# Ten tables loaded as 125 partitions of eight consecutive rows, one DMA each, issued right behind the first index load

## The chip, the cores and the metric

One core of one Trainium2 chip runs the whole program. The metric is the device time of one execution in microseconds. Before the change, three runs gave 389.63, 387.07 and 392.48, median 389.63.

## The reference, cut to what matters

A recommendation model for 2048 samples: 26 embedding look-ups, all pairwise dot products of the 27 vectors (26 embeddings and one dense vector of 128), then three dense layers.

```python
e = jnp.stack([tbl_0[ids[:, 0]], ..., tbl_25[ids[:, 25]]], axis=1)     # (2048, 26, 128)
T = jnp.concatenate([r_dense[:, None, :], e], axis=1)                  # N = 27
Z = jnp.einsum('bnd,bmd->bnm', T, T)[:, iu0, iu1]                      # upper triangle, 351 values
h = jnp.concatenate([Z, r_dense], axis=1)                              # 479
h = jnp.maximum(h @ W_top1 + b_top1, 0.0)                              # 512
h = jnp.maximum(h @ W_top2 + b_top2, 0.0)                              # 256
y = h @ W_top3
```

Ten of the tables have 1000 rows, all others 1250 or more.

## The kernel before

The 2048 samples are worked off in eight passes of 256 (two tiles, k = 0 and 1, of 128). Two ways lead from a table to the transposed embedding `xt` that the dot products read:

- Sixteen features per tile are gathered by GpSimd, one indirect DMA per feature (L390). GpSimd issues 16 for tile 0 and 16 for tile 1 of each pass and waits only for the tile's index block, `idx_ready[k]`. TensorE then transposes them in five groups, "turns" g = 0 to 4 (L669; a group is four features, the first has the dense vector and three gathered ones, the last has one), and ScalarE copies each group out (L537).
- The ten tables of 1000 rows (`TABLED`) are kept on chip as a high and a low part in `table`. A look-up is then 16 matmuls of a one-hot matrix against eight chunks of the table (L680), and ScalarE copies the result (L548). VectorE makes a one-hot by comparing the wide indices `ids_wide` with the row number `row_of` (L439).

To fill `table`, SyncE loads pieces into four staging slots of [128, 1024] (`stage`: all of `zs` and three parts of `zb`). There are 13 pieces: ten tables, `w2`, and two halves of `w1`. ScalarE rounds each piece to the high part (`piece_to_hi`, L590), VectorE subtracts to get the low part (`piece_to_lo`, L473, both inputs in SBUF). Piece n + 4 is loaded once piece n has been split. A table is stored with row 128c + p in chunk c of partition p, which takes two DMAs: 896 rows over 128 partitions and seven chunks (L291), and the last 104 rows in the eighth chunk (L294).

SyncE's order at the start is fixed by hand: index block and dense block of tile 0, three wide index rows, index and dense block of tile 1, two wide index rows, and then the 13 pieces, of which some are followed by one more wide index row. Only behind the last piece and two small loads comes `next_tile(0, 0)`: the index block of pass 1, tile 0 (L262), on which GpSimd's 33rd gather waits. Every DMA of SyncE is in one queue.

VectorE's order in pass 0 is: one-hot t, then low part of table t, for t = 0 to 2; low part t, then one-hot t, for t = 3 to 9; the low parts of the last three pieces; then the first one-hots of pass 1 between copies of dot products (L425). In pass 0 TensorE makes five look-ups, the turns of tile 0, five look-ups, four turns of tile 1, the first dot products (L692), turn 4, and the other dot products. Pass 1 begins with turns 0 and 1, look-up 0, turns 2 and 3, look-up 1, turn 4, and eight look-ups. Passes 1 to 6 are a loop that also carries the dense layers (L698 to L700) of the pass before.

Of the kernel before, what the change touches and what calls it, by code (L numbers as in the profile page):

```python
# [26 lines left out]
F32 = mybir.dt.float32  # L27
# [7 lines left out]
P = 128  # L35
# [18 lines left out]
def dlrm_tower(nc, dense, ids, ids_rows, tables, w1, w2, b2, w3, out):  # L54
# [19 lines left out]
    ZROWS = HALF + COLS  # L74
    GT = P // GROUP
    TC = STAGE // P
    ROWS = [tables[f].shape[0] for f in TABLED]
    SLOTS = NT // 2

    ids_t = ids.rearrange("(t p) f -> t p f", p=P)  # L80
# [39 lines left out]
    with ExitStack() as ctx:  # L120
# [6 lines left out]
        def sem(name):  # L127
            return ctx.enter_context(nc.semaphore(name))
# [46 lines left out]
        consts_zero = sem("consts_zero")  # L175
        consts_made = sem("consts_made")
        zps_zero = sem("zps_zero")
        stage_zero = sem("stage_zero")
        stage_loaded = [sem(f"stage_loaded{h}") for h in range(len(stage))]
        piece_hi = sem("piece_hi")  # L180
        piece_lo = sem("piece_lo")
# [75 lines left out]

        @block.sync
        def _(sp):
            def load_tile(i, k):  # L260
                t = TILES * i + k
                sp.dma_start(idx[:, k, :], ids_t[bass.ds(t, 1), :, :].rearrange("a p f -> p (a f)")  # L262
                             ).then_inc(idx_ready[k], 16)
                sp.dma_start(emb[:, k, 0, :], dense_t[bass.ds(t, 1), :, :].rearrange("a p d -> p (a d)")
                             ).then_inc(dense_ready[k], 16)

            def load_ids_wide(i, t):

                done = NT * i + t - SLOTS + 1
                if not isinstance(done, int) or done > 0:  # L270
                    sp.wait_ge(onehot_made, done)
                    sp.sem_inc(sp_passed, 1)
                sp.dma_start(ids_wide[:, t % SLOTS, :],
                             ids_rows[t:t + 1, bass.ds(i * NS, NS)].to_broadcast([P, NS])
                             ).then_inc(ids_wide_loaded[t % SLOTS], 16)

            load_tile(0, 0)
            for t in range(BUFS):
                load_ids_wide(0, t)
            load_tile(0, 1)  # L280
            for t in range(BUFS, SLOTS):
                load_ids_wide(0, t)
            sp.wait_ge(stage_zero, len(stage))
            for n, (kind, x) in enumerate(PIECES):
                if piece_before(n) is not None:
                    sp.wait_ge(piece_lo, piece_before(n) + 1)
                loaded, to = stage_loaded[STAGE_OF[n]], stage[STAGE_OF[n]]
                if kind == "table":
                    full, rows = ROWS[x] // P, tables[TABLED[x]]
                    view = to.rearrange("p (c d) -> p c d", d=P)  # L290
                    sp.dma_start(view[:, 0:full, :], rows[0:full * P, :].rearrange("(c p) d -> p c d", p=P)  # L291
                                 ).then_inc(loaded, 16)
                    if ROWS[x] > full * P:
                        sp.dma_start(view[0:ROWS[x] - full * P, full, :], rows[full * P:ROWS[x], :]  # L294
                                     ).then_inc(loaded, 16)
                elif kind == "w2":
                    sp.dma_start(to.rearrange("p (c o) -> p c o", o=H2), w2.rearrange("(c p) o -> p c o", p=P)
                                 ).then_inc(loaded, 16)
                else:
                    sp.dma_start(to.rearrange("p (c o) -> p c o", o=H1), w1[:, x:x + WPC, :]  # L300
                                 ).then_inc(loaded, 16)
                if len(stage) <= n < len(stage) + NT - SLOTS:
                    load_ids_wide(0, n - len(stage) + SLOTS)

            sp.dma_start(w3s[:], w3).then_inc(small_loaded, 16)
            sp.dma_start(b2s[:], b2).then_inc(small_loaded, 16)

            def bounce_out(i, writes):

                for e in range(2):  # L310
                    sp.wait_ge(z_taken[e], ZU * i + ZU)
                    sp.sem_inc(sp_passed, 1)
                if not (isinstance(i, int) and i == 0):
                    sp.wait_ge(bounce_read, 16 * READS * i)
                    sp.sem_inc(sp_passed, 1)
                write_bounce(sp, writes, bounce_written)

            def bounce_in(i, reads):
                sp.wait_ge(bounce_written, written_before(i + 1))
                sp.sem_inc(sp_passed, 1)  # L320
                if i_is(i, PASSES - 1):
                    sp.wait_ge(pool_written, 16 * POOL_WRITES)
                if isinstance(i, int) and i == 0:
                    sp.wait_ge(bias_step, 1)
                else:
                    sp.wait_ge(zs_lo_made, i)
                read_bounce(sp, i, reads, bounce_read)

            def next_tile(i, k):

                sp.wait_ge(ring_full, fill_number(i, ("turn", k, TG - 1)) + 1)
                sp.sem_inc(sp_passed, 1)
                load_tile(i + 1, k)

            def one_pass(i):
                for t in range(SLOTS, SLOTS + BUFS):
                    load_ids_wide(i, t)
                bounce_out(i - 1, WRITE)
                next_tile(i, 0)
                for t in range(SLOTS + BUFS, NT):  # L340
                    load_ids_wide(i, t)
                bounce_in(i - 1, READ)
                for t in range(SLOTS):
                    load_ids_wide(i + 1, t)
                next_tile(i, 1)

            next_tile(0, 0)
            for t in range(SLOTS):
                load_ids_wide(1, t)
            next_tile(0, 1)  # L350
            one_pass(1)
            with sp.Fori(2, PASSES - 1) as i:
                one_pass(i)
            for t in range(SLOTS, SLOTS + BUFS):
                load_ids_wide(PASSES - 1, t)
            bounce_out(PASSES - 2, WRITE)
            for t in range(SLOTS + BUFS, NT):
                load_ids_wide(PASSES - 1, t)
            bounce_in(PASSES - 2, READ)

            bounce_out(PASSES - 1, WRITE[:-POOL_WRITES])
            bounce_in(PASSES - 1, READ[:-POOL_READS])
            sp.wait_ge(bounce_read, read_before(PASSES))
            sp.wait_ge(pool_read, 16 * POOL_READS)

        def piece_dmas(kind, x):
            return 2 if kind == "table" and ROWS[x] % P else 1

        def piece_loaded(n):
            return 16 * sum(piece_dmas(*PIECES[x]) for x in range(n + 1) if STAGE_OF[x] == STAGE_OF[n])  # L370

        def piece_split(kind, x):
            if kind == "table":
# [7 lines left out]
        def _(pool):  # L381
# [11 lines left out]
                        ).then_inc(gathered[k][g], 16)  # L393

            nc.gpsimd.memset(ident[:], 0.0).then_inc(consts_zero, 1)
            nc.gpsimd.iota(row_of_int[:], pattern=[[P, TC]], base=0, channel_multiplier=1).then_inc(consts_made, 1)
            pool.wait_ge(consts_zero, 1)
            nc.gpsimd.affine_select(out=ident[:], in_=ident[:], compare_op=ALU.not_equal, fill=1.0, base=0,
                                    pattern=[[-1, P]], channel_multiplier=1).then_inc(consts_made, 1)
# [31 lines left out]
        def _(dve):  # L431
# [38 lines left out]
            def piece_to_lo(n):  # L470
                hi, lo = piece_split(*PIECES[n])
                dve.wait_ge(piece_hi, n + 1)
                nc.vector.tensor_tensor(lo, stage[STAGE_OF[n]], hi.bitcast(F32), ALU.subtract).then_inc(piece_lo, 1)  # L473

            def one_pass(i, mlp, last):
                for t in range(BUFS, NT):
# [31 lines left out]

            for e in range(2):
                nc.vector.memset(zps[e][HALF // 2:HALF, :, :], 0.0).then_inc(zps_zero, 1)  # L510
            for piece in stage:
                nc.vector.memset(piece[:, min(ROWS) // P * P:], 0.0).then_inc(stage_zero, 1)

            dve.wait_ge(consts_made, 2)
            nc.vector.tensor_copy(row_of[:], row_of_int[:]).then_inc(rows_made, 1)
            dve.wait_ge(rows_made, 1)
            for t in range(BUFS):
                make_onehot(0, t)
                piece_to_lo(t)
            one_pass(0, mlp=False, last=False)  # L520
            with dve.Fori(LAG, PASSES - 1) as i:
                one_pass(i, mlp=True, last=False)
# [7 lines left out]
        def _(act):  # L530
# [56 lines left out]

            def piece_to_hi(n):
                act.wait_ge(stage_loaded[STAGE_OF[n]], piece_loaded(n))
                nc.scalar.copy(piece_split(*PIECES[n])[0], stage[STAGE_OF[n]]).then_inc(piece_hi, 1)  # L590

            def take_mlp(i, what):
                if what[0] == "l1":
# [59 lines left out]
        def _(pe):  # L653
# [18 lines left out]
            def look_up(i, t):  # L672
                ps = open_bank(i, ("look", t))
                pe.wait_ge(onehot_made, NT * i + t + 1)
                if i_is(i, 0):
                    pe.wait_ge(piece_lo, t + 1)
                for c in range(TC):
                    kk = min(P, ROWS[t] - c * P)
                    for h in range(2):
                        last = nc.tensor.matmul(ps[:, 0:NS], table[0:kk, t, h, c, :], onehot[0:kk, t % BUFS, c, :],  # L680
                                                start=(c == 0 and h == 0), stop=(c == TC - 1 and h == 1))
                last.then_inc(ring_full, 1)

# [157 lines left out]
```

## Time and profile before

| | |
|---|---|
| time, median of three runs | 389.63 us |
| time of the profiled execution | 387.44 us |
| its span in the profile | 385.6 us |
| busy: TensorE, VectorE, ScalarE, GpSimd | 86%, 61%, 40%, 67% |
| DMA | 47.22 MB, mean 122 GB/s |

The profiled execution's time is its span and 1.84 us around it. All positions below are microseconds from the span's start. In the profile PE is TensorE, DVE is VectorE, ACT is ScalarE, POOL is GpSimd, SP is SyncE, and SPq is SyncE's issuing of a DMA: its duration is that of the issue, not of the transfer.

### The profile page before, as it was taken

Reading aid. Unit: us, or ns where it says so; the run is one execution under the profiler, and the core shown is the slowest. Engines: PE = TensorE matmul, PEld = TensorE weight load, DVE = VectorE, ACT = ScalarE, POOL = GpSimd, SP = SyncE. Lnnn points to the kernel's source line nnn. Section 1 sums busy time; section 2 is a strip of 40 time slices with the busy share of each in tenths; the row PEclk is TensorE's granted clock in tenths of the full one; section 3 lists DMA queues with packets and bytes.
Section 4 is the critical chain, followed back from the end, with each engine's and each line's share of the span. In section 5 each row is a group of like instructions: output and inputs, shape, how many; then the busy total and the mean of one; then the engine's idle time right before and its main releaser. Section 6 shows DMA issues by size and latency. Waiting matters only on the chain.

```text
span 385.6 us, 10690 instructions
## 1 busy us (share of the span) xinstructions
PE 332.4 (86%) x4208; PEld 317.0 (82%) x4208; DVE 236.8 (61%) x173; ACT 152.5 (40%) x254; POOL 257.1 (67%) x269
## 2 busy tenths in 40 slices
PE   0178659499999999999999999999999999998665
PEld 0177558399989998999899998999899989988564
DVE  4299967278736964597449771986369735941110
ACT  1176543234245424534443425442454245344212
POOL 5788887777777777777777776777677767701200
PEclk9999998889999999999999999999999999999969
DMA  2999645546347652567246624666265627501300
GB/s 73 247 276 259 208 101 92 179 100 116 86 77 207 126 108 59 174 154 99 79 145 177 98 89 95 186 125 102 66 201 129 113 60 166 147 22 48 105 2 0
DMA packets 50015, 47.22 MB, mean 122 GB/s; under 512 B 21100, under 2 KB 43908, under 8 KB 49998
## 3 DMA queue, kind: packets, MB, share of 16 engines
q1 hardware_dynamic: 41598, 29.89, 34.3%
q0 software_dynamic: 8384, 17.09, 16.2%
q8 instruction: 12, 0.20, 0.2%
q14 instruction: 5, 0.04, 0.0%
q10 hardware_dynamic: 16, 0.01, 0.0%
HBM read 38.09 MB, written 8.86 MB: 122 GB/s over the span
## 4 chain that ended last, share of the span: by engine, by line
PE 72%; POOL 11%; DMA 5%; issue 5%; ACT 4%; SPq 2%; DVE 1%; POOLq 0%
PE ring L680 35%; PE zps L692 14%; POOL emb L390 11%; PE ring L669 7%; PE ring L698 6%; PE ring L699 5%; PE ring L700 5%; DMA emb<-tbl,idx 3%; ACT xt L537 2%; DMA bounce<-zb 1%; SPq L234 1%; DMA idx<-ids 1%; SPq L242 1%; DMA zs<-bounce 0%; ACT xt L548 0%
## 5 line engine op out<-in xcount | busy, mean ns | idle before, releaser
L390 POOL DMA_INDIRECT emb<-tbl,idx x256 | 252.7, 987 | 84.1 <-issue 75.9
L439 DVE TENSOR_TENSOR onehot<-ids_wide,row_of 128x2048 fp32r<-128x2048 int32 x80 | 179.7, 2281 | 41.4 <-PE ring L680 38.0
L680 PE MATMUL ring<-onehot,table 128*128 128x256 f32 (+1 forms) x1280 | 164.2, 289 | 25.6 <-DVE table L473 19.2
L680 PEld LDWEIGHTS ring<-onehot,table 128*128 128x128 f32 (+1 forms) x1280 | 159.4, 196 | 27.3 <-issue 20.2
L548 ACT COPY xt<-ring 128x256 f32<-128x256 f32 x80 | 55.1, 688 | 86.6 <-PE ring L680 86.4
L692 PEld LDWEIGHTS zps<-xt 128*54 128x54 f32 x2048 | 55.2, 132 | 11.3 <-issue 5.9
L692 PE MATMUL zps<-xt 128*54 128x54 f32 x2048 | 58.6, 217 | 5.3 <-ACT xt L537 3.7
L537 ACT COPY xt<-ring 128x512 f32<-128x512 f32 (+1 forms) x80 | 44.7, 642 | 10.4 <-PE ring L669 10.1
L425 DVE COPY zb<-zps 118x432 f32<-118x432 f32 x32 | 19.3, 603 | 46.6 <-PE zps L692 46.6
L669 PE MATMUL ring<-ident,emb 128*128 128x128 f32 x272 | 36.6, 278 | 10.0 <-DMA emb<-tbl,idx 9.7
L698 PE MATMUL ring<-zs_hi,w_hi 117*128 117x256 f32 (+2 forms) x128 | 38.2, 298 | 5.5 <-DVE zs_lo L467 4.8
L669 PEld LDWEIGHTS ring<-ident,emb 128*128 128x128 f32 x272 | 30.7, 142 | 11.6 <-issue 10.9
L699 PE MATMUL ring<-zs_lo,w_hi 117*128 117x256 f32 (+2 forms) x128 | 37.2, 290 | 0.0
L700 PE MATMUL ring<-zs_hi,w_lo 117*128 117x256 f32 (+2 forms) x128 | 36.8, 287 | 0.0
L425 ACT COPY zb<-zps 118x432 f32<-118x432 f32 x32 | 16.6, 520 | 44.0 <-PE zps L692 44.0
L698 PEld LDWEIGHTS ring<-zs_hi,w_hi 117*128 117x128 f32 (+2 forms) x128 | 25.3, 197 | 6.5 <-issue 5.2
L449 DVE SCALAR_TENSOR_TENSOR h_lo<-ring,h_hi 128x512 fp32r<-128x512 f32 x16 | 11.1, 691 | 30.4 <-ACT h_hi L554 30.4
L554 ACT ACTIVATE h_hi<-ring 128x512 fp32r<-128x512 f32 x16 | 9.6, 598 | 42.9 <-PE ring L700 42.9
L699 PEld LDWEIGHTS ring<-zs_lo,w_hi 117*128 117x128 f32 (+2 forms) x128 | 25.4, 199 | 0.0
L700 PEld LDWEIGHTS ring<-zs_hi,w_lo 117*128 117x128 f32 (+2 forms) x128 | 25.4, 199 | 0.0
L698 PE MATMUL ring<-h_hi,w_hi 128*128 128x256 f32 x64 | 18.7, 292 | 1.6 <-DVE h_lo L449 1.6
L699 PE MATMUL ring<-h_lo,w_hi 128*128 128x256 f32 x64 | 17.9, 279 | 0.0
(34 smaller groups left out, 135.8 us busy)
## 6 DMA issues: line engine op xcount, KB each, us to landing
ids_wide<-ids_rows SPq DMA_DIRECT2D x80, 128.0 KB
bounce<-zb SPq DMA_DIRECT2D x32, 182.2 KB
emb<-tbl,idx POOLq DMA_INDIRECT x256
zb<-tbl SPq DMA_DIRECT2D x7, 448.0 KB
bounce<-zb SPq DMA_DIRECT2D x30, 87.8 KB
zs<-bounce SPq DMA_DIRECT2D x84, 27.0 KB
zs<-tbl SPq DMA_DIRECT2D x3, 448.0 KB
emb<-dense SPq DMA_DIRECT2D x16, 64.0 KB
```

Source lines behind the costliest of these rows:

```text
L390: pool.indirect_dma_start(emb[:, k, x, :], None, tables[f], bass.IndirectOffsetOnAxis(ap=idx[:, k, f:f + 1].bitcast(U32), axis=0),).then_i ...
L425: last = copy(zb[0:ZROWS, :, s0:s0 + UNIT], zps[e][0:ZROWS, :, 0:COLS].rearrange("p g m -> p m g"))
L439: nc.vector.tensor_tensor(onehot[:, t % BUFS, :, :], ids_wide[:, t % SLOTS, :].unsqueeze(1).to_broadcast([P, TC, NS]), row_of[:].unsqueeze ...
L449: nc.vector.scalar_tensor_tensor(out=h1_lo[:, 2 * x:2 * x + 2, :].rearrange("p o s -> p (o s)"), in0=ring[bank(i, ("l1", x))][:], scalar=0 ...
L537: nc.scalar.copy(xt[:, k, :, fs[0]:fs[-1] + 1], ring[bank(i, what)][:, 0:len(fs) * P].rearrange("p (f s) -> p s f", f=len(fs))).then_inc(r ...
L548: nc.scalar.copy(xt[:, :, :, NG + t], ring[bank(i, what)][:, 0:NS].rearrange("p (k s) -> p k s", k=TILES)).then_inc(ring_taken, 1)
L669: last = nc.tensor.transpose(ps[:, x * P:(x + 1) * P], emb[:, k, f, :], ident[:])
L680: last = nc.tensor.matmul(ps[:, 0:NS], table[0:kk, t, h, c, :], onehot[0:kk, t % BUFS, c, :], start=(c == 0 and h == 0), stop=(c == TC - 1 ...
L692: last = nc.tensor.matmul(zps[e][h * HALF:h * HALF + COLS, g, 0:COLS], pair, pair, start=True, stop=True)
L698: nc.tensor.matmul(ps, w_hi, x_hi, start=first, stop=False)
L699: nc.tensor.matmul(ps, w_hi, x_lo, start=False, stop=False)
L700: return nc.tensor.matmul(ps, w_lo, x_hi, start=False, stop=last_one)
```

## The change

Each of the ten tables is loaded by one DMA that puts eight consecutive rows on one partition: 1000 rows are 125 partitions of 4096 contiguous bytes. The one-hots are made to match, by another pattern of the row numbers. The staging slots no longer have to be zeroed; splits and look-up matmuls work on 125 partitions. On SyncE the table loads move ahead: table 0 comes right behind the first index block, ahead of the dense block and the wide index rows. On VectorE one-hots 0 and 1 are made ahead of the first low part.

```diff
-    ROWS = [tables[f].shape[0] for f in TABLED]
+    KP = tables[TABLED[0]].shape[0] // TC
...
-            load_tile(0, 0)
-            for t in range(BUFS):
-                load_ids_wide(0, t)
-            load_tile(0, 1)
-            for t in range(BUFS, SLOTS):
-                load_ids_wide(0, t)
-            sp.wait_ge(stage_zero, len(stage))
+            load_idx(0, 0)
             for n, (kind, x) in enumerate(PIECES):
                 if piece_before(n) is not None:
                     sp.wait_ge(piece_lo, piece_before(n) + 1)
                 loaded, to = stage_loaded[STAGE_OF[n]], stage[STAGE_OF[n]]
                 if kind == "table":
-                    full, rows = ROWS[x] // P, tables[TABLED[x]]
-                    view = to.rearrange("p (c d) -> p c d", d=P)
-                    sp.dma_start(view[:, 0:full, :], rows[0:full * P, :].rearrange("(c p) d -> p c d", p=P)
+                    sp.dma_start(to[0:KP, :], tables[TABLED[x]].rearrange("(p c) d -> p (c d)", c=TC)
                                  ).then_inc(loaded, 16)
-                    if ROWS[x] > full * P:
-                        sp.dma_start(view[0:ROWS[x] - full * P, full, :], rows[full * P:ROWS[x], :]
-                                     ).then_inc(loaded, 16)
...
-                if len(stage) <= n < len(stage) + NT - SLOTS:
+                if n == 0:
+                    for t in range(BUFS):
+                        load_ids_wide(0, t)
+                elif n == 1:
+                    load_dense(0, 0)
+                    load_tile(0, 1)
+                elif n == 2:
+                    for t in range(BUFS, SLOTS):
+                        load_ids_wide(0, t)
+                elif len(stage) <= n < len(stage) + NT - SLOTS:
                     load_ids_wide(0, n - len(stage) + SLOTS)
...
-            nc.gpsimd.iota(row_of_int[:], pattern=[[P, TC]], base=0, channel_multiplier=1).then_inc(consts_made, 1)
+            nc.gpsimd.iota(row_of_int[:], pattern=[[1, TC]], base=0, channel_multiplier=TC).then_inc(consts_made, 1)
...
-                nc.vector.tensor_tensor(lo, stage[STAGE_OF[n]], hi.bitcast(F32), ALU.subtract).then_inc(piece_lo, 1)
+                rows = piece_rows(n)
+                nc.vector.tensor_tensor(lo[0:rows], stage[STAGE_OF[n]][0:rows], hi[0:rows].bitcast(F32), ALU.subtract
+                                        ).then_inc(piece_lo, 1)
...
-            for piece in stage:
-                nc.vector.memset(piece[:, min(ROWS) // P * P:], 0.0).then_inc(stage_zero, 1)
...
-            for t in range(BUFS):
-                make_onehot(0, t)
-                piece_to_lo(t)
+            make_onehot(0, 0)
+            make_onehot(0, 1)
+            piece_to_lo(0)
+            make_onehot(0, 2)
+            piece_to_lo(1)
+            piece_to_lo(2)
...
-                    kk = min(P, ROWS[t] - c * P)
                     for h in range(2):
-                        last = nc.tensor.matmul(ps[:, 0:NS], table[0:kk, t, h, c, :], onehot[0:kk, t % BUFS, c, :],
+                        last = nc.tensor.matmul(ps[:, 0:NS], table[0:KP, t, h, c, :], onehot[0:KP, t % BUFS, c, :],
```

`piece_rows(n)` is 125 for a table and 128 otherwise; the high part is cut in the same way.

## Rows read from the trace of the kernel before

**Rows 1.** The page: busy time; then the DMA engines' busy tenths in 40 slices.

```profile
PE 332.4 (86%) x4208; PEld 317.0 (82%) x4208; DVE 236.8 (61%) x173; ACT 152.5 (40%) x254; POOL 257.1 (67%) x269
...
DMA  2999645546347652567246624666265627501300
```

**Rows 2.** The chain that ended last: three pieces between 0 and 96.

```profile
0.75 1.78 DMA idx<-ids
...
70.82 4.30 DMA emb<-tbl,idx
...
79.97 15.61 PE ring L680 x128
```

**Rows 3.** Waits of PE from 0 to 80: for what, us in total, times, longest.

```profile
PE ring L669 <- DMA emb<-tbl,idx: 9.7, 2, 5.7
```

**Rows 4.** Timeline of PE, 50 to 82: start, us, what, [idle before].

```profile
55.88 0.63 PE L669 MATMUL ring<-ident,emb 128*128 128x128 f32 x4 [3.98 <-DMA emb<-tbl,idx]
...
66.96 2.16 PE L680 MATMUL ring<-onehot,table 128*128 128x256 f32 x16
...
75.25 1.09 PE L669 MATMUL ring<-ident,emb 128*128 128x128 f32 x4 [5.70 <-DMA emb<-tbl,idx]
76.00 3.76 PE L680 MATMUL ring<-onehot,table 128*128 128x256 f32 x16
```

**Rows 5.** Timeline of POOL: the gathers 1, 31, 33, 40 and 47.

```profile
3.49 1.18 POOL L390 DMA_INDIRECT emb<-tbl,idx  x1 [2.08 <-DMA idx<-ids]
...
48.50 2.92 POOL L390 DMA_INDIRECT emb<-tbl,idx  x1 [0.30 <-issue]
...
52.97 1.25 POOL L390 DMA_INDIRECT emb<-tbl,idx  x1 [0.30 <-issue]
...
62.03 0.94 POOL L390 DMA_INDIRECT emb<-tbl,idx  x1 [0.30 <-DMA idx<-ids]
...
70.82 0.94 POOL L390 DMA_INDIRECT emb<-tbl,idx  x1 [0.30 <-issue]
```

**Rows 6.** Timeline of DVE, 44 to 66.

```profile
44.92 1.22 DVE L473 TENSOR_TENSOR table<-zb,table 128x1024 fp32r<-128x1024 f32 x1
46.05 2.28 DVE L439 TENSOR_TENSOR onehot<-ids_wide,row_of 128x2048 fp32r<-128x2048 int32 x1
48.25 2.35 DVE L473 TENSOR_TENSOR w_lo<-zb,w_hi 128x1024 fp32r<-128x1024 f32 x2
52.18 1.23 DVE L473 TENSOR_TENSOR w_lo<-zs,w_hi 128x1024 fp32r<-128x1024 f32 x1 [1.58 <-ACT w_hi L590]
...
58.15 0.61 DVE L425 COPY zb<-zps 118x432 f32<-118x432 f32 x1 [2.03 <-PE zps L692]
```

**Rows 7.** Busy by window; last three columns: granted clock, DMA share, GB/s.

```profile
41.20:42.20 1.00, 0.43 (x4) 0.47 (x5) 1.00 (x2) 0.94 (x2) 0.70 (x2) 1.00 0.96 320
...
76.00:79.60 3.60, 3.60 (x19) 3.60 (x18) 0.00 (x0) 0.67 (x1) 2.69 (x4) 0.50 0.25 63
```

**Rows 8.** DMA queues, 354.4 to 357.2, 27-row writes: packets, MB, share of 16 engines.

```profile
q1 hardware_dynamic: 80, 0.43, 50.6%
```

**Rows 9.** DMA of 2 to 10, index block: KB, us to landing.

```profile
idx<-ids SPq DMA_DIRECT2D x1, 13.0 KB, 6.1
```

**Rows 10.** Timeline of SP: the DMA issues, 43 to 63.

```profile
42.83 0.34 SPq L300 DMA_DIRECT2D zs<-w  x1
...
44.24 0.36 SPq L262 DMA_DIRECT2D idx<-ids  x1
```

**Rows 11.** DMA queues from 41 to 43: packets, MB, share of 16 engines.

```profile
q1 hardware_dynamic: 120, 0.43, 62.7%
q0 software_dynamic: 63, 0.13, 17.4%
```

**Rows 12.** DMA queues from 39 to 40.4, where w2 lands.

```profile
q1 hardware_dynamic: 176, 0.16, 34.0%
```

**Rows 13.** Timeline of ACT, 43 to 54: the rounding of one piece.

```profile
51.06 1.09 ACT L590 CAST w_hi<-zs 128x1024 fp32r<-128x1024 f32 x1
```

More of the change, by code:

```diff
@@ L76, in dlrm_tower @@
     TC = STAGE // P
-    ROWS = [tables[f].shape[0] for f in TABLED]
+    KP = tables[TABLED[0]].shape[0] // TC
+    assert all(tables[f].shape[0] == KP * TC for f in TABLED)
     SLOTS = NT // 2
@@ L177, in dlrm_tower @@
         zps_zero = sem("zps_zero")
-        stage_zero = sem("stage_zero")
         stage_loaded = [sem(f"stage_loaded{h}") for h in range(len(stage))]
@@ L259, in _, with load_idx, load_dense @@
         def _(sp):
-            def load_tile(i, k):
[L261 to L265, printed above, removed]
+            def load_idx(i, k):
+                sp.dma_start(idx[:, k, :], ids_t[bass.ds(TILES * i + k, 1), :, :].rearrange("a p f -> p (a f)")
+                             ).then_inc(idx_ready[k], 16)
+            def load_dense(i, k):
+                sp.dma_start(emb[:, k, 0, :], dense_t[bass.ds(TILES * i + k, 1), :, :].rearrange("a p d -> p (a d)")
+                             ).then_inc(dense_ready[k], 16)
+            def load_tile(i, k):
+                load_idx(i, k)
+                load_dense(i, k)
             def load_ids_wide(i, t):
@@ L364, in _, with piece_rows @@
             sp.wait_ge(pool_read, 16 * POOL_READS)
-        def piece_dmas(kind, x):
-            return 2 if kind == "table" and ROWS[x] % P else 1
         def piece_loaded(n):
-            return 16 * sum(piece_dmas(*PIECES[x]) for x in range(n + 1) if STAGE_OF[x] == STAGE_OF[n])
+            return 16 * sum(1 for x in range(n + 1) if STAGE_OF[x] == STAGE_OF[n])
+        def piece_rows(n):
+            return KP if PIECES[n][0] == "table" else P
         def piece_split(kind, x):
@@ L589, in piece_to_hi @@
                 act.wait_ge(stage_loaded[STAGE_OF[n]], piece_loaded(n))
-                nc.scalar.copy(piece_split(*PIECES[n])[0], stage[STAGE_OF[n]]).then_inc(piece_hi, 1)
+                rows = piece_rows(n)
+                nc.scalar.copy(piece_split(*PIECES[n])[0][0:rows], stage[STAGE_OF[n]][0:rows]).then_inc(piece_hi, 1)
             def take_mlp(i, what):
```

## The prediction

> **What bounds the kernel now.** I read the page first: TensorE is busy 86%, GpSimd 67% [rows 1]. That names TensorE, and from 80 us on it is right: the passes are closed there. The change touches only the first pass, so the question is what sets the moment at which that steady part begins, the third look-up of pass 1 at 79.97 [rows 2]. The waits of TensorE up to 80 us give it: 9.7 us in two pieces, both on gathered rows, the longer 5.70 at 75.25 [rows 3, 4]. The chain of waits says what lies behind: the DMA of the gather issued at 70.82, landed 4.30 us later, with its transposes [rows 2]. That is the 47th gather, the last that turn 3 of pass 1 needs, and the timeline of GpSimd shows gathers from 3.49 on with only 0.30 between them [rows 5]. The chain names an index load before the gather at 62.03, but this gather is the eighth of its tile and also came after 0.30, so it waited for nothing [rows 5]. So: up to 80 us the end is set by 47 gathers in a row, not by the tables.
>
> TensorE has room before 79.97. It waited 5.70; after it the granted clock was 0.50, 1.2 GHz [rows 7], and look-up 1 took 3.76 instead of 2.16, 1.6 more, and four transposes 1.09 instead of 0.63, 0.4 to 0.5 more [rows 4]; and VectorE waited 2.03 for dot products that had themselves waited 3.98 for gather 31 [rows 4, 6]. The tables' side can thus slip by 5.7 + 1.6 + 0.4 + 2.0 = 9.7 us before it sets the end.
>
> **The number of DMA engines.** The table loads leave in 125 rows instead of 128 (and 104). In the trace, w1 with 128 rows fills the 16 engines: share 0.96 at 320 GB/s [rows 7]. The bounce writes with 27 rows, queued one behind the other, hold 50.6% of 16 engines, 8.1, though work is waiting [rows 8]. 27 has the divisor 9 and none from 10 to 16; 9 of 16 is 56%, and 8.1 is 90% of 9. I read it so: a transfer is cut into equal shares by rows, and 125 = 5 x 5 x 5 leaves five. The Trainium skill (DMA: Bandwidth & Descriptors, section on why a DMA increments its semaphore by 16) states this as a rule, the largest number up to 16 that divides the outermost dimension, and adds that SyncE's transfers take the lowest-numbered engines; the trace's 8.1 of 9 agrees with the first, and no row here shows the second. That all ten loads fall on the same five is my assumption: no row shows it, and if they rotated over the 16, each engine would carry a third of the load and the case would be rival C.
>
> **The parts, costed.** Removed: the zeroing of staging slots, ten second DMAs and the small packets. All this lay beside the gathers; it gives nothing to the path. The iota and the cut to 125 partitions cost nothing: instructions and columns stay as they are. One-hot 1 ahead of the first low part: look-up 0 starts up to 2.28 later than it could, and behind it on VectorE everything of pass 0; TensorE's room of 9.7 hides it, and VectorE will wait for tables from the third on, so it is not added below either.
>
> The table loads ahead of the rest of the queue: GpSimd's first gather needs only the index block, issued first as before at 0.75 and landed after 1.78 [rows 2]. No change at 3.49.
>
> The queue. SyncE's transfers run in order: an index block, 1.78 alone, took 6.1 behind three wide rows [rows 2, 9]. So each of the five engines must get through all that is ahead of the next thing somebody waits for. That thing is not a table. It is the index block of pass 1, tile 0, issued behind w1 (44.24 before, w1 at 42.83) [rows 10]. GpSimd needs it for gather 33, at 52.97 before [rows 5]. On one of the five engines there lie ahead of it:
>
> - 10 tables of 125 packets, 25 on each engine, 250 packets. A packet of 4 KB: between 41 and 43 us queue 1 had 120 packets in 62.7% of 32 engine-us, 20.1, so 0.167 each (some are small) [rows 11]. 250 x 0.167 = 41.8.
> - w1, 2 x 8 packets as large: 2.7.
> - ten wide rows and w2, 80 + 32 packets of 1 KB: 176 packets in 34% of 22.4 engine-us are 0.043 each [rows 12]: 4.8.
> - the first 32 gathers, one packet each: 63 packets, two gathers, in 17.4% of 32 engine-us, 5.6, so 2.8 for a gather and 0.17 for each engine [rows 11]: 5.4.
> - small blocks: 0.3.
>
> Sum 55.0. At the share of 0.96 that a full queue reached [rows 7], 57.3; the first packet starts some 1.5 us after an issue at 1.2 (1.78 less its own transfer), at 2.7, and the signal comes 0.2 after the last. The index block lands at 60.2. Gather 33 starts at 60.3 instead of 52.97: 7.3 late.
>
> GpSimd and VectorE. Gather 31 took 2.92 instead of 0.94 because VectorE ran two low parts, 2.35 us, from 48.25 on; its end is 0.8 behind theirs [rows 5, 6]. A gather that would begin in a low part waits for its end. Before, only the last low part (52.18) touched a gather behind 32, for 0.31 (1.25 less 0.94) [rows 5, 6]. Now look where the last low parts fall: table 9 lands w2, w1 and a few gathers before the index block, 5 us, at 55.2; rounding 1.1 [rows 13], low part and one-hot 1.22 + 2.28 [rows 6]: at about 59.8 begins the pair, ends 62.2 and holds gather 33 for some 1.75; the last, 4 us on, costs between 0 and 1.2, on average 0.6. Sum 1.75 + 0.6 - 0.3 = 2.05. (Before gather 33 the low parts hold GpSimd as they did, but there it now waits for the index block anyway.) What VectorE does to gathers is thus 2.05, and gather 47 is 7.3 + 2.05 = 9.4 late. Its landing took 3.5 us behind the gather's end, beside the bounce writes of pass 0; these come later too, so I leave it. TensorE again idles before it and again finds the low clock. From 79.97 on nothing changes.
>
> 387.44 + 9.4 = 396.8 for a profiled execution. The median of the runs was 2.2 above it: 389.63 + 9.4 = 399.0.
>
> Bounds. Nothing in the trace runs five engines alone. If gathers and tables overlap fully on an engine (5.4 less), and the queue is always full, the index block lands at 52.5 and only part of the low parts' 2.05 is left: +2. If the five are as busy as the nine of the bounce writes, 90%, the sum is 61.1, 3.8 more: +13; with packets at 0.18, +16. I take the share of 0.96, since w1's packets are the same.
>
> **The rivals.**
> - A, above: the index block behind the tables. +9.4, from +2 to +16.
> - B: five engines, but the index block passes the tables, on engines or a queue that are free. Then the tables themselves are left: low part of table 9 at 56.3 instead of 44.92, 11.4 late, less 9.7 of room: +1.7 (-1 to +6). Against it: the 6.1 us in the queue [rows 9].
> - C, the other side: the loads spread over 16 engines, whatever the row count. Then the tables are quick, SyncE comes to the index block earlier than 44.24, and the 47 gathers set the end, as now. The low parts come up to 10 us earlier, all still beside gathers; a change of up to 2 us from how they meet: -1 (-3 to +1). It decides from the point where the index block lands before 52.97. For it: no row has 125 rows. Against it: 8.1 engines held [rows 8].
> - D: faster by over 2%. The 47 gathers at 0.94 + 0.30, from 3.49, would alone be over at 61.8; gather 47 ends at 71.76 [rows 5]. Low parts make that 10 us, and 13 low parts remain; three quarters of their cost would have to vanish. 0.02.
>
> **How the numbers follow.** A 0.78, B 0.08, C 0.12, D 0.02. About 2% is what a measurement of this kernel can tell from no change: 7.8 us. Of A, three quarters lie above +7.8: slower 0.60. The rest of A, B and C: same 0.38. Faster 0.02. The range for 8 in 10 leaves out C's lower part and A's upper end: +1.4 to +16.4, 391 to 406.
>
> **What would show it.** Right: GpSimd has one wait for an index block of about 7 us between gathers 32 and 33, which starts near 60; DMA share between 10 and 50 us near 0.35 to 0.45 where it was 0.9 to 1.0 [rows 1]; the first low part at 12 to 14, table 9's near 56; TensorE waits for tables during pass 0 and for gather 47 until about 84.6; the third look-up of pass 1 near 89.4. Gather 33 near 53 with tables late is B; share near 1.0 in bursts and tables every 3.3 us is C. The prediction is wrong if the five engines are much slower or faster than 0.167 us a packet, or if SyncE's queue isn't in order.

## The result, and the profile after

| | before | after |
|---|---|---|
| median | 389.45 us (4 runs) | 399.14 us (4 runs, 398.7 to 399.45) |
| ratio | | 1.0244, interval 1.0171 to 1.0316 |
| profiled execution | 387.44 us, span 385.6 | 398.7 us, span 396.6 |

The change makes the kernel slower by 2.4%, 11.0 us in the spans. That it is slower is clear, as the interval leaves out 1; that it is slower by more than 2% is not, as the interval begins at 1.7%. The page of the changed kernel, answering to [rows 1]:

```profile
PE 339.9 (86%) x4208; PEld 324.3 (82%) x4208; DVE 237.0 (60%) x169; ACT 152.9 (39%) x254; POOL 251.0 (63%) x269
...
PEclk9995995978999999999999999999999999999969
DMA  6555554355834773465436662656256627501300
```

The DMA engines, nearly full from 10 to 38 us before (0.96 of 16), are about half busy there; the busy shares of the compute engines are about what they were, except GpSimd's, which fell from 67% to 63%. The waits of POOL in the first 100 us (what for; us in total, times, longest):

```profile
POOL emb L393 <- DMA idx<-ids: 19.4, 2, 17.4
POOL emb L393 <- issue: 18.0, 59, 0.3
```

Before, the gathers ran through. Now GpSimd stands 17.4 us for an index block. The timeline of POOL, gathers 32, 33, 34, 37 and 47, answering to [rows 5]:

```profile
44.60 0.95 POOL L393 DMA_INDIRECT emb<-tbl,idx  x1 [0.30 <-issue]
62.94 1.34 POOL L393 DMA_INDIRECT emb<-tbl,idx  x1 [17.39 <-DMA idx<-ids]
64.58 0.97 POOL L393 DMA_INDIRECT emb<-tbl,idx  x1 [0.30 <-issue]
...
68.35 1.47 POOL L393 DMA_INDIRECT emb<-tbl,idx  x1 [0.30 <-issue]
...
81.47 0.94 POOL L393 DMA_INDIRECT emb<-tbl,idx  x1 [0.30 <-issue]
```

Gather 33 is 9.97 us late and gather 47 10.65. The chain that ended last, from the landing of table 8 to the steady part, shows why (start, us, what):

```profile
53.57 1.05 ACT table L597
...
54.65 1.24 DVE table L477
...
55.90 0.33 SPq L294
...
57.30 4.84 DMA idx<-ids
...
81.47 4.53 DMA emb<-tbl,idx
...
87.22 3.41 PE ring L686 x16
...
90.85 9.18 PE ring L686 x73
```

Table 8 lands, is rounded and split, and its staging slot is free. Only then can SyncE issue the last piece and, behind it, the index block, at 57.30 where it was 44.24 before [rows 10]. The block then takes 4.84 us to land; the first index block, with nothing ahead of it, took 1.78 [rows 2]. The third look-up of pass 1 comes at 90.85 instead of 79.97: 10.88 of the 11.0 us. TensorE's waits before it are now longer for tables than for gathers:

```profile
PE ring L686 <- DVE table L477: 17.3, 3, 14.7
PE ring L686 <- DVE onehot L442: 12.2, 3, 5.4
PE zps L698 <- DVE zb L428: 3.3, 3, 1.5
PE ring L676 <- DMA emb<-tbl,idx: 3.2, 1, 3.2
```

This list alone would put the blame on the tables. But the wait that ends last, at 86.13, is the one for the gather, the smallest of these four. After it look-up 1 again takes 3.76 us; the granted clock from 86.9 to 90.6 was 0.50, 1.2 GHz (columns as in [rows 7]):

```profile
86.90:90.60 3.70, 3.70 (x20) 3.70 (x18) 0.00 (x0) 0.67 (x1) 2.79 (x4) 0.50 0.37 112
```

How many engines carry a table can be read where nothing else moves. From 53.8 to 56 all packets are of 4 KB, and by the order of the queue they are those of table 9 (queue: packets, MB, share of 16 engines):

```profile
q1 hardware_dynamic: 69, 0.28, 31.6%
```

31.6% of 16 is 5.06 engines. 35.2 engine-us x 0.316 over 69 packets is 0.161 us for one of 4 KB.

### The profile page after: what moved, and what is told of

The parts are those of the page before. It is cut to its first block, busy times and chain, and to the rows that moved or that the text cites. A ratio compares the mean times of both kernels' runs of the same rounds, so it can differ in the third digit from the quotient of the medians.

```text
span 396.6 us, 10676 instructions
## 1 busy us (share of the span) xinstructions
PE 339.9 (86%) x4208; PEld 324.3 (82%) x4208; DVE 237.0 (60%) x169; ACT 152.9 (39%) x254; POOL 251.0 (63%) x269
## 4 chain that ended last, share of the span: by engine, by line
PE 69%; DMA 15%; ACT 4%; POOL 3%; issue 3%; DVE 3%; SPq 2%; DVEq 0%; POOLq 0%
PE ring L686 34%; PE zps L698 12%; DMA zs<-tbl 9%; PE ring L676 6%; PE ring L704 6%; PE ring L705 5%; PE ring L706 5%; POOL emb L393 3%; ACT xt L543 2%; DMA ids_wide<-ids_rows 2%; DMA idx<-ids 1%; DMA bounce<-zb 1%; DMA emb<-tbl,idx 1%; DVE onehot L442 1%; SPq L234 1%
## 5 line engine op out<-in xcount | busy, mean ns | idle before, releaser
L393 POOL DMA_INDIRECT emb<-tbl,idx x256 | 246.6, 963 | 100.1 <-issue 76.7
L686 PE MATMUL ring<-onehot,table 125*128 125x256 f32 x1280 | 172.1, 298 | 31.2 <-DVE table L477 17.3
L686 PEld LDWEIGHTS ring<-onehot,table 125*128 125x128 f32 x1280 | 166.8, 204 | 33.2 <-issue 27.1
L698 PEld LDWEIGHTS zps<-xt 128*54 128x54 f32 x2048 | 53.8, 130 | 13.8 <-issue 6.7
L698 PE MATMUL zps<-xt 128*54 128x54 f32 x2048 | 57.2, 214 | 7.8 <-ACT xt L543 3.7
L676 PE MATMUL ring<-ident,emb 128*128 128x128 f32 x272 | 37.5, 283 | 5.4 <-DMA emb<-tbl,idx 3.2
L676 PEld LDWEIGHTS ring<-ident,emb 128*128 128x128 f32 x272 | 31.6, 145 | 7.2 <-issue 3.8
```

What stands on the lines that cost most here:

```text
L393: pool.indirect_dma_start(emb[:, k, x, :], None, tables[f], bass.IndirectOffsetOnAxis(ap=idx[:, k, f:f + 1].bitcast(U32), axis=0),).then_i ...
L676: last = nc.tensor.transpose(ps[:, x * P:(x + 1) * P], emb[:, k, f, :], ident[:])
L686: last = nc.tensor.matmul(ps[:, 0:NS], table[0:KP, t, h, c, :], onehot[0:KP, t % BUFS, c, :], start=(c == 0 and h == 0), stop=(c == TC - 1 ...
L698: last = nc.tensor.matmul(zps[e][h * HALF:h * HALF + COLS, g, 0:COLS], pair, pair, start=True, stop=True)
```

## The experiments

All are compared by the span of one profiled execution, 385.6 before and 396.6 after, and, where the kernel was run several times, by the ratio of its times to those of the kernel before. The span of one kernel scatters: that of the kernel before lay between 383.6 and 388.6 in 47 of 48 further executions, and at 389.8 in one. So a difference of one to three us between two spans shows little by itself, and the ratio with its interval decides.

**Undo the row count alone.** The changed kernel with

```diff
-                    sp.dma_start(to[0:KP, :], tables[TABLED[x]].rearrange("(p c) d -> p (c d)", c=TC)
-                                 ).then_inc(loaded, 16)
+                    rows = tables[TABLED[x]].rearrange("(p c) d -> p (c d)", c=TC)
+                    sp.dma_start(to[0:112, :], rows[0:112, :]).then_inc(loaded, 16)
+                    sp.dma_start(to[112:KP, :], rows[112:KP, :]).then_inc(loaded, 16)
```

and the counts of `piece_loaded` to match.

> The changed kernel, but each table is loaded by two DMAs, partitions 0 to 111 (112 = 7 x 16) and 112 to 124 (13). Layout, order of the queue and one-hots are those of the changed kernel. Theory A (125 rows leave the transfer on five DMA engines, and the index block of pass 1, tile 0, comes late behind the tables): the tables land every 3 to 3.5 us instead of every 5.1, the index block is there before GpSimd needs it, GpSimd runs its 47 gathers without the wait of 17.4 us, and the span falls from 396.6 to between 382 and 387. Rival (the new order of SyncE's queue, not the row count, makes the index block late): the span stays at 394 to 397 and the wait stays above 10 us.

Span 385.1, ratio 0.997 (0.9936 to 1.0004). The same bytes, layout and order in twice as many DMAs take the whole loss back. GpSimd waits no more for the index block of pass 1, and TensorE's longest wait for gathered rows is again like the one before the change:

```profile
POOL emb L394 <- issue: 21.3, 70, 0.3
POOL emb L394 <- DMA idx<-ids: 2.4, 2, 2.1
...
PE ring L677 <- DMA emb<-tbl,idx: 9.2, 2, 5.3
```

(2.1 is the wait for the first index block of all, the other is the usual gap of 0.30.)

**Two more row counts.** In the changed kernel, `KP` is set to 124, and to 120 in a second run. Both leave out the last rows of each table, 8 and 40, and serve for timing only:

```diff
-    KP = tables[TABLED[0]].shape[0] // TC
+    KP = 124
...
-                    sp.dma_start(to[0:KP, :], tables[TABLED[x]].rearrange("(p c) d -> p (c d)", c=TC)
+                    sp.dma_start(to[0:KP, :], tables[TABLED[x]][0:KP * TC, :].rearrange("(p c) d -> p (c d)", c=TC)
```

> The changed kernel with 124 partitions for each table instead of 125, so the last 8 rows of each of the ten tables are left out; still one DMA of 4096 bytes a partition. Theory A: shares go by divisors, 124 = 4 x 31 leaves four engines with 31 packets each instead of five with 25. Six more packets of some 0.16 us for ten tables are 9 to 10 us more in the queue: index block landed near 72, span 404 to 408. Rival (an uneven row count costs something fixed, or 125 packets are slow by themselves): 396 to 397, as for 125.

> The changed kernel with 120 partitions for each table, so the last 40 rows of each table are left out. Theory A: 120 = 15 x 8 gives fifteen engines, the tables land as fast as with 112 and 13 rows in two DMAs: span 383 to 387, no wait of GpSimd for the index block. Rival (a count that is no multiple of 16 is slow): above 392.

Each of the two was executed once. 124 rows: span 406.9. 120 rows: 382.4, a little below the expected 383. GpSimd's longest waits for an index block, with 124 and with 120 (2.0 is that for the first block of all):

```profile
POOL emb L392 <- DMA idx<-ids: 27.8, 2, 25.9
...
POOL emb L392 <- DMA idx<-ids: 2.0, 1, 2.0
```

One row fewer costs 10.3 us and five fewer give 14.2 back. Both are far outside the scatter, and the bytes change by 1% and 4% only, so it is the divisors of the count and not the bytes. In the run with 124, from 61.5 to 64, where again only a table moves:

```profile
q1 hardware_dynamic: 64, 0.26, 25.6%
```

25.6% of 16 is 4.1 engines: 124 = 4 x 31. The Trainium skill (DMA: Bandwidth & Descriptors, section on why a DMA increments its semaphore by 16) gives the largest divisor up to 16, so 5, 4 and 15 for 125, 124 and 120; 5.06 and 4.1 engines agree, and for 120 no run here shows the number of engines, only that the loss is gone. That the loads share the same engines is shown indirectly: in the changed kernel table 9 was issued at 39.76, and from 53.8 on, with table 8 landed, it was still moving on five engines while eleven had nothing to do. On engines of its own it would have been over long before.

**One part alone.** The layout in the old order, and the order with the old layout. The first is the changed kernel with the queue and VectorE's first steps put back; the second is the kernel before with

```diff
-            load_tile(0, 0)
-            for t in range(BUFS):
-                load_ids_wide(0, t)
-            load_tile(0, 1)
-            for t in range(BUFS, SLOTS):
-                load_ids_wide(0, t)
+            sp.dma_start(idx[:, 0, :], ids_t[0, :, :]).then_inc(idx_ready[0], 16)
             sp.wait_ge(stage_zero, len(stage))
```

and the other small loads behind pieces 0, 1 and 2, and one-hot 1 ahead of low part 0.

> Only the layout and the single DMA of 125 rows, in the queue order and the one-hot order of the kernel before. Theory A: the loss comes with the row count, so it is here too, and larger, as the tables begin 4 us later in the queue: index block landed at 63 to 67, span 397 to 402. Rival (the order is at fault): 384 to 388.

> Only the new queue order and one-hot order, with the tables as before in two DMAs of 128 and 104 rows and the staging slots zeroed. Theory A: 16 and 13 engines work, the index block comes in time, and the 47 gathers set the end as before: span 383 to 387. TensorE starts its first look-up at 12 to 15 us instead of 18.3 and nothing of that reaches the end. Rival (the order is at fault): 393 to 397.

Layout alone: span 400.0, ratio 1.0363 (1.0309 to 1.0417), and a wait of 20.8 us; the new order takes some 3.4 us of that back. Order alone: span 384.0, ratio 0.9972 (0.9945 to 1.0), and look-up 0 starts at 13.31 instead of 18.3, and of these five microseconds at most one or two reach the end:

```profile
13.31 6.01 PE L687 MATMUL ring<-onehot,table 128*128 128x256 f32 x32 [13.31 <-DVE table L477]
```

**The index block or the tables.** The changed kernel, with a buffer of its own for one index block:

```diff
+                    sp.dma_start(idx_one[:, :], ids_t[TILES, :, :]).then_inc(idx_one_ready, 16)
...
+            pool.wait_ge(idx_one_ready, 16)
+            pool.wait_ge(ring_full, fill_number(0, ("turn", 0, TG - 1)) + 1)
+            for g in range(TG):
...
+                    pool.indirect_dma_start(
+                        emb[:, 0, x, :], None, tables[f],
+                        bass.IndirectOffsetOnAxis(ap=idx_one[:, f:f + 1].bitcast(U32), axis=0),
+                    ).then_inc(gathered[0][g], 16)
+            gather_tile(1, 1)
-            with pool.Fori(LAG, PASSES) as i:
+            with pool.Fori(LAG + 1, PASSES) as i:
```

> The changed kernel, but the index block of pass 1, tile 0, has a buffer of its own and is loaded behind the second table, so that gather 33 waits only until the transposes of pass 0, tile 0, have read the rows it overwrites; the tables are still one DMA of 125 rows. Theory A: the wait of 17.4 us is gone, gather 33 starts at 46 instead of 62.9, gather 47 is done near 65, and the tables are what is left: TensorE waited 3.2 us for gather 47 and then ran 2.0 us slower at the low clock, so the third look-up of pass 1 comes 5 to 6 us earlier, at about 85.4, and the span is 390 to 392. Rival (the tables set the end themselves, the index block does not matter): 396 to 397. Rival (the gathers alone set it): 380 to 385.

Span 391.9, ratio 1.0184 (1.0119 to 1.0249). The 17.4 us are gone (GpSimd now waits 7.0 us, but only behind gather 48, and TensorE waits for no gather up to 100 us). Look-up 1 takes 2.16 us again, and still 6.3 us of the loss are there: the tables' own price. TensorE comes to look-up 1 of pass 1 without a wait:

```profile
81.94 2.16 PE L701 MATMUL ring<-onehot,table 125*128 125x256 f32 x16
83.94 1.04 PE L691 MATMUL ring<-ident,emb 128*128 128x128 f32 x8
84.73 2.16 PE L701 MATMUL ring<-onehot,table 125*128 125x256 f32 x16
```

Both sides are late by their own cause, 11 and 6, and the end takes the larger.

**What low parts cost the gathers.** With the row count put right, the 47 gathers are again the bound, so the next runs try what holds them. A hold is here the time that a gather takes beyond its usual 0.94 us, while VectorE runs a low part. The kernel before, and the kernel with 112 and 13 partitions, with each low part in halves:

```diff
-                nc.vector.tensor_tensor(lo, stage[STAGE_OF[n]], hi.bitcast(F32), ALU.subtract).then_inc(piece_lo, 1)
+                for h in range(2):
+                    cut = slice(h * STAGE // 2, (h + 1) * STAGE // 2)
+                    last = nc.vector.tensor_tensor(lo[:, cut], stage[STAGE_OF[n]][:, cut],
+                                                   hi[:, cut].bitcast(F32), ALU.subtract)
+                last.then_inc(piece_lo, 1)
```

> The kernel before, with each of the 13 low parts made by two subtractions of 512 columns instead of one of 1024. Theory: a gather that would begin while a low part runs waits for its end; those holds made about 10 us of the 71.8 at which gather 47 ended. A piece of 0.6 us is met by fewer gathers and holds them for less, so 3 to 6 us of the 10 go: span 380 to 383. Rival (the cost to GpSimd is the total time of the subtractions, however they are cut, or TensorE takes over as the bound): 385 to 387.

> The loads as 112 and 13 partitions in the changed order, and each low part in two halves. If both theories hold: no wait for an index block, holds of GpSimd down from about 10 us to 4 to 7: span 379 to 383, the fastest so far. Rival: 384 to 386, as with 112 and 13 rows alone.

On the kernel before: span 383.6, ratio 0.9948 (0.9913 to 0.9984), less than expected. The holds did fall, from 0.84 to some 0.3 each, and gather 33 could have started at 45.8 instead of 52.97, but then GpSimd waited 3.2 us for its index block, the next thing in line, and was held 1.4 by the last pieces:

```profile
48.75 0.94 POOL L390 DMA_INDIRECT emb<-tbl,idx  x1 [3.21 <-DMA idx<-ids]
49.99 2.31 POOL L390 DMA_INDIRECT emb<-tbl,idx  x1 [0.30 <-issue]
```

Gather 47 began at 67.81, 3 us sooner, and took 6.20 us to land where it had been 4.30, so 1.3 us reached the third look-up. With 112 and 13 partitions, whose tables and index block come sooner, the wait is 0.84 and the ratio 0.9916 (0.9878 to 0.9953). Its span of 379.5 was the shortest of seven; their median was 382.1. The two intervals overlap, so which of the two kernels is faster is not settled.

**Both together, and finer cuts.** The row count split, the early index block, and low parts in two or four pieces:

> The same with low parts in two pieces: only the early index block is added to the run with 112 and 13 partitions and halves. Theory: only the wait of 0.8 us for the index block goes and a little of the holds moves: span 378 to 379.5. Rival (the index block's lateness was worth more, as it shifts how gathers and low parts meet): below 377.5.

> Loads as 112 and 13 partitions, the index block of pass 1, tile 0, early in its own buffer, and each low part in four pieces of 256 columns. In the run with halves GpSimd still waited 0.8 us for the index block and was held some 0.3 us in eleven gathers. Theory: both go, gather 47 begins near 62 instead of 64.7, TensorE still waits for it, and the span falls from 379.5 to between 376 and 378.5. Rival (TensorE, VectorE or the landing of the gathers now sets the end): 379 to 381.

Halves: span 376.5, ratio 0.9844 (0.9789 to 0.9899), the lowest ratio of this study, against 1.0244 for the changed kernel. The profiled execution was the quickest of four, with spans of 376.5, 378.9, 379.8 and 380.7. So the one span lies in the rival's range and the median of the four, 379.4, in that of the theory; the run does not decide between them, and its interval still touches that of halves without the early block. What the trace of the quick execution shows, against that of halves alone: gather 47 began 0.83 us sooner (63.84 for 64.67), just the wait that was taken away; it took 4.48 us from its start to its landing instead of 5.16; and something I had left out came on top: TensorE's wait for it fell from 4.43 to 1.93 us, and after it the granted clock stayed at 1.00 (2.4 GHz), so look-up 1 took 2.16 us where it had been 3.38 with halves alone and 3.76 before:

```profile
68.45 0.63 PE L695 MATMUL ring<-ident,emb 128*128 128x128 f32 x4 [1.93 <-DMA emb<-tbl,idx_one]
68.83 2.16 PE L705 MATMUL ring<-onehot,table 125*128 125x256 f32 x16
...
68.90:70.80 1.90, 1.90 (x18) 1.90 (x17) 0.00 (x0) 0.66 (x1) 1.59 (x2) 1.00 0.62 201
```

Quarters: span 383.5, ratio 0.9923 (0.9888 to 0.9958). That is above both ranges of the expectation, and 3.9 us above the halves by medians (7 by the two spans). The holds of the first 32 gathers add up to 7.2 us, where they were 2.3 with halves, and my theory of the holds fell. It said that a gather waits for the piece it meets, so that finer is better. The timelines of POOL and DVE in this run:

```profile
33.15 1.99 POOL L397 DMA_INDIRECT emb<-tbl,idx  x1 [0.30 <-issue]
35.44 0.94 POOL L397 DMA_INDIRECT emb<-tbl,idx  x1 [0.30 <-issue]
36.68 1.99 POOL L397 DMA_INDIRECT emb<-tbl,idx  x1 [0.30 <-issue]
```

```profile
32.89 1.42 DVE L495 TENSOR_TENSOR table<-zb,table 125x256 fp32r<-125x256 f32 x4
34.24 2.28 DVE L458 TENSOR_TENSOR onehot<-ids_wide,row_of 128x2048 fp32r<-128x2048 int32 x1
36.43 1.42 DVE L495 TENSOR_TENSOR table<-zb,table 125x256 fp32r<-125x256 f32 x4
```

The gather of 33.15 ends at 35.14, 0.83 behind the end of all four pieces (34.31): it did not get in between them. And the holds repeat, one every second gather. Yet earlier in the same run a gather did get in between four pieces:

```profile
22.69 1.15 POOL L397 DMA_INDIRECT emb<-tbl,idx  x1 [0.30 <-issue]
...
22.27 1.43 DVE L495 TENSOR_TENSOR table<-zb,table 125x256 fp32r<-125x256 f32 x4 [2.86 <-ACT table L616]
```

It was held for 0.21 only and ended 0.14 behind the four pieces, too soon to have waited for the last one. What fits is the rhythm. VectorE's period is 3.54 us here; two gathers are 2 x 1.245 = 2.49, three would be 3.74 and don't fit, so each period loses 3.54 - 2.49 = 1.05, which is 1.99 - 0.94. Before, low parts came every 3.33 us and the holds were 0.84 = 3.33 - 2.49. In the changed kernel the tables came every 5.07 us (first low parts at 18.31 and 58.90, eight periods); four gathers are 4.98, and little was lost: three holds, 1.45 us in all, behind the second low part. Gather 32 ended at 45.55 instead of 52.67. With 3.40 us for halves, five gathers (6.23) fit in two periods (6.80). I found this afterwards, and no run tests it; why a gather gets in between two pieces at one time and not at another is open.

## Why the prediction was right, and where it missed

The forecast was 399.0 us for the median and 396.8 for a profiled execution; 399.14 and 398.7 were measured. The mechanism was as forecast: five engines, and the index block of pass 1, tile 0, behind the tables. But terms of the sum were off in both directions, one was wrong in kind, and the median came out closer than the sum deserves.

- **What bounds the kernel**: right. An earlier look-up 0 brought at most one or two us (order alone), and in every run but one TensorE's last wait before the third look-up was for gather 47. The one is that with the early index block and late tables, where the tables set the end.
- **Five engines**: right, 5.06 measured. 0.167 us a packet was 0.161 with the engines to themselves.
- **The index block at 60.2**: it landed at 62.14. Table 9 was rounded from 57.82 on, against 55.2 forecast, and behind it the index block came 4.3 us later, against 5. The time was lost at the start. From the rounding of table 0 to that of table 1 it took 8.9 us (8.36 to 17.23), with three wide rows between them, where 25 x 0.167 + 24 x 0.043 makes 5.2. The term "ten wide rows and w2, 0.043 each" is the one I hold too small, since w2's packets served as its row [rows 12]. The kernel before shows another rate for wide rows, from 3 to 5 us, when wide rows and a few small blocks are in the queue and no table has been issued (DMA packets; then queue 1):

```profile
DMA packets 175, 0.17 MB, mean 83 GB/s; under 512 B 12, under 2 KB 175, under 8 KB 175
...
q1 hardware_dynamic: 175, 0.17, 28.6%
```

By that rate a wide row of 128 KB takes some 1.6 us, an estimate, and three in a row 3.7 us more than my 0.34 each, which is what was missing. It was not tried alone, and wide rows that stood singly between two later tables did not cost as much. From table 1 to 9 the period was 5.07, near the sum's own (25 x 0.167 + 8 x 0.043 + 3.2 x 0.17 = 5.06, over 0.96 = 5.3). The sum also left out that SyncE can issue the block only when table 8 has been split. That cost little, as table 9 kept its engines busy until 57.8. The 0.2 us for the signal had no row behind it, and no run measures it.

- **Gather 33 right behind the block**: missed by 0.7. It started 0.80 behind the landing, not 0.1. The first gather had started 0.96 behind its block [rows 2, 5], so a row was there to read.
- **Low parts hold gathers by 2.05**: too much. Gather 33 met the pair of low parts at 62.24 (2.49 long) and was held for 0.40 only: it ended at 64.28, before the second low part did (64.73); gather 37 was held for 0.53 by the last low part, two others for 0.03 and 0.11: 1.07 instead of 1.75 + 0.6. From gather 33 to 47 the delay grew by 0.68 (9.97 to 10.65), not by 2.05. So the sum was 2.64 short up to gather 33 and 1.37 too long behind it, together about the 1.25 between 9.4 and 10.65.
- **"One wait of about 7 us"**: wrong, it was 17.4. I had kept the holds ahead of gather 33 as they were; the holds of the first 32 gathers fell from 9.4 to 2.2 us. This cost nothing, since the time was waited off anyway, but the step "the low parts hold GpSimd as they did" is false.
- **DMA share of 0.35 to 0.45**: 0.54 from 10 to 50, where it had been 0.88, not 0.9 to 1.0 throughout. First low part 13.35 (12 to 14 forecast), third look-up 90.85 (89.4).
- **Rival B**, the tables alone: +1.7 forecast, 6.3 measured by the run with the early index block. There table 9 was split from 60.55 on, 15.6 late; less the room of 9.7 that is 5.9. The room of 9.7 fits to 0.4 us; the arrival of the tables was again forecast too early.
- **Rival C**, sixteen engines: -1 forecast; -0.5 in the span with 112 and 13 partitions, within the scatter.

The profiled execution rose by 11.26 us and the median by 9.7. The kernel before scatters by 5 us from run to run (387.07 to 392.48), the changed one by 0.75, so a forecast of the median to 0.14 us is luck. The base of the forecast was high as well: in later sets of 13 to 19 executions the medians of the kernel before were 387.4 to 387.8.

## What to carry to other kernels

Before you make a transfer "better", count its rows: the divisors of the outermost dimension decide how many DMA engines work, and 125 long rows on five engines lose to 128 short ones on sixteen; two DMAs of 112 and 13 rows cost one more issue and give the engines back. Look not only for who waits for the transfer, but for what small thing is queued behind it and who waits for that. And where two engines meet in a steady rhythm, look at the period too: here cutting the work finer made the holds larger. That the period is the reason fits the numbers, but was not tested.

## What was not expected of the hardware

A subtraction of VectorE with both inputs in SBUF can hold a gather that starts meanwhile, but whether the gather gets in between two of them is not the same each time. The kernel before has two such cases, alike to 0.01 us in how they meet. The pair of low parts at 48.25 held gather 31 for 1.98 us, to its own end [rows 5, 6]. That at 23.78 held a gather for 0.84 only, and the gather ended at 25.82, before the pair did at 26.13:

```profile
23.78 2.35 DVE L473 TENSOR_TENSOR table<-zb,table 128x1024 fp32r<-128x1024 f32 x2
24.04 1.78 POOL L390 DMA_INDIRECT emb<-tbl,idx  x1 [0.30 <-issue]
```

Why is open. The pair that met gather 33 in the changed kernel is no clean case, as its second low part had to wait until its rounding was over at 63.47, which left a gap:

```profile
62.39 1.08 ACT L597 CAST w_hi<-zb 128x1024 fp32r<-128x1024 f32 x1
```

The first 32 gathers lost 7.1 us less in the changed kernel (they ended at 45.55 instead of 52.67). Part of this is that only seven low parts ran beside them instead of twelve; but each also cost less, 0.3 us instead of 0.8.
